# Attention by value with the masked quarter of the diagonal blocks left out, by 64-row products

### Which function is being tuned?

```python
x = x + _L0_attn_ref(_layernorm(x), ...)      # then the experts
x = x + _L1_attn_ref(_layernorm(x), ...)      # then the gated feed-forward part
# layer 0:
scores = jnp.where(causal, scores, jnp.finfo(scores.dtype).min)
probs = jax.nn.softmax(scores, axis=-1)
attn = jnp.einsum('bkgst,btkd->bskgd', probs, vh)
# layer 1:
rel = pos[None, :] - pos[:, None]
bias = jnp.where(rel > 0, NEG_INF, slopes[:, :, None, None] * rel)
attn = jax.nn.softmax(scores + bias[None], axis=-1)
out = jnp.einsum('bkgqs,bksd->bkgqd', attn, v)
```

### Which lines change?

The host exchanges the two halves of 64 tokens in every second token tile, going in and coming out. Keys and queries of an odd tile then lie with their later half first, so that in a diagonal block of an odd tile the masked quarter is the other one. With the even tile's untouched, the 64 key rows that a half of the queries needs alone lie in rows 0 to 63 for the first diagonal block and in rows 64 to 127 for the second. In `pv` the half of the queries that sees all keys of its block takes products of 128 rows and 256 columns (4 heads x 64), the other half takes products of 64 rows and 256 columns, one for each diagonal block in turns, on the lower and on the upper half of the array's rows. Both signals to the readers now come behind the last products. An odd mask and odd distances are made on GpSimd, the former ahead of VectorE's start.

```diff
+        tri_odd = rel[:, P:2 * P]
...
-                        mm3(turned[:, 0, :, :], v_hi[:, v0, :], v_lo[:, v0, :], pt_hi[:, 0, :, :],
-                            pt_lo[:, 0, :, :]).then_inc(s_pv, 1)
+                        low, high = slice(0, P // 2), slice(P // 2, P)
+
+                        mm3(turned[:, 0, :, high], v_hi[:, v0, :], v_lo[:, v0, :], pt_hi[:, 0, :, high],
+                            pt_lo[:, 0, :, high])
                         mm3(turned[:, 1, :, :], v_hi[:, v0, :], v_lo[:, v0, :], pt_hi[:, 1, :, :],
                             pt_lo[:, 1, :, :], stop=False)
-                        mm3(turned[:, 1, :, :], v_hi[:, v1, :], v_lo[:, v1, :], pt_hi[:, 2, :, :],
-                            pt_lo[:, 2, :, :], start=False).then_inc(s_pv, 1)
+                        mm3(turned[:, 1, :, low], v_hi[:, v1, :], v_lo[:, v1, :], pt_hi[:, 2, :, low],
+                            pt_lo[:, 2, :, low], start=False, stop=False)
+                        for v, pt in ((v_lo, pt_hi), (v_hi, pt_lo), (v_hi, pt_hi)):
+                            last = v is v_hi and pt is pt_hi
+                            first_tile = nc.tensor.matmul(turned[:, 0, :, low], v[low, v0, :], pt[low, 0, :, low],
+                                                          start=v is v_lo, stop=last)
+                            second_tile = nc.tensor.matmul(turned[:, 1, :, high], v[high, v1, :], pt[high, 2, :, high],
+                                                           start=False, stop=last)
+                        first_tile.then_inc(s_pv, 1)
+                        second_tile.then_inc(s_pv, 1)
...
+                            see = tri_odd.unsqueeze(1).to_broadcast([P, HEADS, P])
                             ins = nc.vector.tensor_tensor(scores1[:, :, P:SEQ], scores1[:, :, P:SEQ], see, ALU.add)
...
-            dve.wait_ge(s_ident, 2)
+            dve.wait_ge(s_ident, 3)
...
+            odd_mask(pool)
             pool_a(pool)
+            pool.wait_ge(s_exp, 2 * GROUPS * BATCH)
             nc.gpsimd.memset(ones[:, :], 1.0).then_inc(s_const, 1)
...
+            last = odd_distances(pool)
             last.then_inc(s_const, 1)
...
+    def halves_of_odd_tiles_changed(a):
+
+        tiles = np.array(a).reshape(NT, 2, P // 2, D)
+        tiles[1::2] = tiles[1::2, ::-1]
+        return tiles
```

More of the change, by code:

```diff
@@ L1820, in _, with odd_mask @@
             dve_d(dve)
+        half_tile = P // 2
+        def odd_mask(pool):
+            late, early = tri_odd[:, 0:half_tile], tri_odd[:, half_tile:P]
+            pool_link(nc.gpsimd.memset(tri_odd, 0.0))
+            pool_link(nc.gpsimd.affine_select(out=late, in_=late, compare_op=ALU.is_ge, fill=MASKED, base=0,
+                                              pattern=[[-1, half_tile]], channel_multiplier=1))
+            nc.gpsimd.affine_select(out=late, in_=late, compare_op=ALU.is_ge, fill=MASKED, base=half_tile - 1,
+                                    pattern=[[0, half_tile]], channel_multiplier=-1)
+            pool_link(nc.gpsimd.affine_select(out=early, in_=early, compare_op=ALU.is_ge, fill=MASKED,
+                                              base=-half_tile, pattern=[[-1, half_tile]], channel_multiplier=1))
+            nc.gpsimd.affine_select(out=early, in_=early, compare_op=ALU.is_ge, fill=0.0, base=-half_tile,
+                                    pattern=[[0, half_tile]], channel_multiplier=1).then_inc(s_ident, 1)
@@ new lines, in odd_distances @@
+        def odd_distances(pool):
+            before = rel[:, P:2 * P]
+            late, early = rel[:, 2 * P:2 * P + half_tile], rel[:, 2 * P + half_tile:3 * P]
+            steps = ((before, -half_tile, P), (late, 0, half_tile), (early, half_tile, half_tile))
+            for part, base, width in steps:
+                pool_link(nc.gpsimd.iota(part, pattern=[[1, width]], base=base, channel_multiplier=-1,
+                                         allow_small_or_imprecise_dtypes=True))
+            pool_link(nc.gpsimd.affine_select(out=late, in_=late, compare_op=ALU.is_ge, fill=MASKED, base=0,
+                                              pattern=[[-1, half_tile]], channel_multiplier=1))
+            nc.gpsimd.affine_select(out=late, in_=late, compare_op=ALU.is_ge, fill=MASKED, base=half_tile - 1,
+                                    pattern=[[0, half_tile]], channel_multiplier=-1)
+            pool_link(nc.gpsimd.affine_select(out=early, in_=early, compare_op=ALU.is_ge, fill=MASKED,
+                                              base=-half_tile, pattern=[[-1, half_tile]], channel_multiplier=1))
+            pool_link(nc.gpsimd.iota(before[0:half_tile, :], pattern=[[1, P]], base=-P - half_tile,
+                                     channel_multiplier=-1, allow_small_or_imprecise_dtypes=True))
+            return nc.gpsimd.iota(early[0:half_tile, :], pattern=[[1, half_tile]], base=-half_tile,
+                                  channel_multiplier=-1, allow_small_or_imprecise_dtypes=True)
@@ L1835, in _ @@
             pool.wait_ge(s_const, 1)
[L1836 to L1844, removed]
+            first = rel[:, 0:P]
+            pool_link(nc.gpsimd.iota(first, pattern=[[1, P]], base=0, channel_multiplier=-1,
+                                     allow_small_or_imprecise_dtypes=True))
+            pool_link(nc.gpsimd.affine_select(out=first, in_=first, compare_op=ALU.is_ge, fill=MASKED,
+                                              base=0, pattern=[[-1, P]], channel_multiplier=1))
+            last = odd_distances(pool)
             last.then_inc(s_const, 1)
@@ L1893 @@
     arrays = {
-        "x_in": np.asarray(L0_attn_q).reshape(TOK, D),
+        "x_in": halves_of_odd_tiles_changed(L0_attn_q).reshape(TOK, D),
         "w_attn": np.concatenate([attn_tiles(qkv[:nq], qkv[nq:nq + nk], qkv[nq + nk:]),
@@ L1916 @@
     r = run_bass_kernel_spmd(nc, [arrays], core_ids=[0])
-    return r.results[0]["out_dram"].reshape(BATCH, SEQ, D)
+    return halves_of_odd_tiles_changed(r.results[0]["out_dram"]).reshape(BATCH, SEQ, D)
```

### Where does the old version spend its time?

The page is one execution under the profiler, slowest core; times in us unless marked ns, Lnnn a source line. Parts: engine busy times, 40 slices in busy tenths (PEclk is TensorE's granted clock), DMA queues, the critical chain, the costliest instruction groups (busy, mean ns, idle before and its releaser), DMA issues.

```text
span 1707.9 us, 28815 instructions
## 1 busy us (share of the span) xinstructions
PE 1664.2 (97%) x9088; PEld 1413.5 (83%) x9088; DVE 1266.8 (74%) x2349; ACT 900.2 (53%) x2448; POOL 592.0 (35%) x714
## 2 busy tenths in 40 slices
PE   8999999999999998998999999999999998899999
PEld 7888888888888887987888888888888886688887
DVE  5788888788888887534778787877787779755655
ACT  2666566656656645332544555555544455555543
POOL 4425354353536254332213131212222104354442
PEclk9999999999999999999999999999999999999999
DMA  4122222221312221001101011010101002021111
GB/s 154 38 69 68 68 76 72 74 77 58 98 39 96 74 90 63 1 1 32 38 9 54 22 39 31 31 31 31 31 31 31 25 0 87 13 83 59 56 61 50
DMA packets 47711, 87.78 MB, mean 51 GB/s; under 512 B 6576, under 2 KB 6576, under 8 KB 47536
## 3 DMA queue, kind: packets, MB, share of 16 engines
q1 hardware_dynamic: 47664, 87.19, 16.2%
HBM read 77.73 MB, written 9.44 MB: 51 GB/s over the span
## 4 chain that ended last, share of the span: by engine, by line
PE 57%; DVE 5%; ACT 2%; issue 1%; POOL 1%; DVEq 0%; ACTq 0%; POOLq 0%
PE ring L323 11%; PE ring L324 10%; PE ring L325 10%; PE scores L323 4%; PE scores L324 4%; PE scores L325 4%; PE turned L323 3%; PE turned L325 3%; PE turned L324 3%; PE scores L745 2%; PE turned L819 2%; PE turned L785 1%; PE turned L812 1%; ACT p L845 1%; DVE ot_lo L954 1%
## 5 line engine op out<-in xcount | busy, mean ns | idle before, releaser
L323 PE MATMUL ring<-xt_hi,w_lo 128*128 128x512 f32 x640 | 251.0, 392 | 3.7 <-issue 1.4
L324 PE MATMUL ring<-xt_lo,w_hi 128*128 128x512 f32 x640 | 249.7, 390 | 0.0
L325 PE MATMUL ring<-xt_hi,w_hi 128*128 128x512 f32 x640 | 249.1, 389 | 0.0
L588 POOL TENSOR_SCALAR w_hi<-w_raw 128x512 fp32r<-128x512 f32 x96 | 67.5, 703 | 490.8 <-PE turned L806 302.5
L323 PE MATMUL ring<-wd_hi,ot_lo 128*128 128x512 f32 x512 | 206.8, 404 | 13.1 <-DVE ot_lo L954 5.7
L836 ACT CAST pt_hi<-turned 128x512 fp32r<-128x512 f32 x192 | 100.7, 594 | 191.5 <-PE turned L812 186.5
L325 PE MATMUL ring<-wd_hi,ot_hi 128*128 128x512 f32 x512 | 200.8, 392 | 0.0
L324 PE MATMUL ring<-wd_lo,ot_hi 128*128 128x512 f32 x512 | 200.2, 391 | 0.0
L564 ACT ACTIVATE lv_early<-code_early 128x512 f32<-128x512 f32 x224 | 123.6, 649 | 56.2 <-POOL code_early L555 56.2
L323 PEld LDWEIGHTS ring<-xt_hi,w_lo 128*128 128x128 f32 x640 | 120.4, 188 | 28.3 <-issue 3.1
L325 PEld LDWEIGHTS ring<-xt_hi,w_hi 128*128 128x128 f32 x640 | 120.1, 188 | 25.6
(11 more groups left out here) (250 smaller groups left out, 4424.3 us busy)
## 6 DMA issues: line engine op xcount, KB each, us to landing
w_raw<-w_attn_dram SPq DMA_DIRECT2D x96, 256.0 KB, 3.0
wd_raw<-w_dense_dram SPq DMA_DIRECT2D x64, 256.0 KB, 2.6
code_early<-codes_dram SPq DMA_DIRECT2D x28, 256.0 KB, 2.7
absmax_early<-absmax_dram SPq DMA_DIRECT2D x56, 128.0 KB, 2.9
kept_dram<-deq_early SPq DMA_DIRECT2D x28, 256.0 KB, 2.0
stage<-kept_dram SPq DMA_DIRECT2D x28, 256.0 KB, 2.7
code_late<-codes_dram SPq DMA_DIRECT2D x14, 256.0 KB, 2.6
absmax_late<-absmax_dram SPq DMA_DIRECT2D x28, 128.0 KB, 2.9
```

The costliest lines, as they stand in the source:

```text
L323: nc.tensor.matmul(o, l_lo, r_hi, start=start, stop=False)
L324: nc.tensor.matmul(o, l_hi, r_lo, start=False, stop=False)
L325: return nc.tensor.matmul(o, l_hi, r_hi, start=False, stop=stop)
```

### How fast was the old version?

| | |
|---|---|
| median of 3 runs | 1710.33 us (1709.3 to 1710.89) |
| profiled execution, its own time and its span | 1709.63 us, 1707.9 us |
| TensorE busy | 1664.2 us (97%) |
| VectorE, ScalarE, GpSimd busy | 74%, 53%, 35% |
| granted clock of TensorE | 0.996 |
| ScalarE's high part of a value product (`ot_hi`, line 851), one | 616 ns |
| VectorE's low part (`ot_lo`, line 954), one | 687 ns |

### What happened to the run time?

The edit cost 0.51% of the run time.

The changed kernel takes 1717.03 us (median of 6 runs, 1714.8 to 1718.97) beside 1710.01 us for the kernel before on the same chip; the ratio is 1.0051, with a 95% interval of 1.004 to 1.0061. The profiled executions have spans of 1717.3 and 1707.9 us at the same granted clock, 0.996 of full speed, the upper of TensorE's two levels (2.4 GHz).

A forecast was written before the change was run, and what follows sets the result against it. TensorE, busy 97% of the span, was taken to set the pace; 1710 - 18.6 (pairs) + 6.4 (entering and leaving the split array) + 5 (late signal) = 1703 us, range 1692 to 1724.

The forecast's parts named there:

- the 64-row products run side by side in pairs and save 18.6 us: Value products: six 64-row products take 0.36 us as pairs, slot total 1.75 instead of 2.04 us, 0.29 us less in 64 slots.
- The way to slower that the prediction named: Value products: 64-row products follow one another at 0.119 us, 2.11 us per slot, kernel 1725 us; chance of slower 0.32.
- entering and leaving the array divided for 64-row products costs 0.1 us per slot, 6.4 us: Value products: switching to the split array and back adds 0.1 us per slot, 6.4 us in all.
- The comparison that led to the estimate: Eight quarter-column products of 512 columns, 1.00 us, against eight full-width ones, 1.04 us; taken to show that split products overlap.
- the sum of 1.75 us: A slot's value products: three wide 0.68 us, six of 256 columns 0.71 us, six 64-row ones in pairs 0.36 us.
- the late signal costs 5 us in some five last slots: Layer ends: first result announced about 1.07 us later; some five last slots lose about 1 us each, 5 us.
- a 2.7 us projection tile: Work behind most slots' value products, claimed to hide ScalarE's 0.62 and VectorE's 0.69 us after the late signal.
- the preparation is free: Extra mask and distance work on GpSimd falls into its idle time; VectorE's start waits for data anyway; no cost.
- the time does not simply follow the spacing of TensorE's products: Whole kernel: TensorE, busy 97% and idle some 44 us, sets the pace, so time was claimed to follow its product spacing.

### Why was the prediction wrong?

A slot is here one of the 64 turns of attention by value, and a border the change from products of 128 rows to products of 64 rows, or back; a slot has two. The prediction was 1703 us, faster; measured were 1717 us, slower by 0.5% (ratio 1.0051). The time lies in the stated range of 1692 to 1724 us, on the other side of the kernel before.

**The main cause** has two parts, of some 5 and 3 us. First, each stretch of 64-row products has two borders that cost TensorE 0.37 us together, where leaving out the masked quarter saves 0.29 us. With the same products, but the first pair moved ahead so that a slot had four borders, the kernel took 1736.77 us, 0.40 us more per slot of layer 1 than the changed kernel. With the three pairs moved ahead of the last products of 128 rows and the first signal straight behind them, 0.4 us earlier, which removes the second part in layer 1, the kernel was still 0.3% slower than before (1713.25 us beside 1708.38). Second, the signal of the first result, moved behind the last product, delays a chain over ScalarE and VectorE by 0.9 us, and in every second slot of layer 1 that chain frees a bank late and holds TensorE up by 0.27 us; giving the signal earlier takes 3.4 us out of 27 slots of layer 1, and by the ratios to the kernel before, 1.0051 and 1.0032, 0.0019 x 1710 = 3 us out of the whole. With the products of before and both signals on the last of them, the kernel took 1720.07 us beside 1710.06; ScalarE then began 0.14 us later still, and the wait was 0.46 to 0.52 us. The two parts therefore depend on each other and are sizes at the changed kernel, not prices that can be added anywhere.

**That the 64-row products run side by side in pairs and save 18.6 us: borne out as a mechanism.** The two products start within 0.01 us of each other, and the third pair follows the second after 0.12 us. The way to slower that the prediction named, products one after another and 1725 us, did not happen.

**That entering and leaving the array divided for 64-row products costs 0.1 us per slot, 6.4 us: mis-sized, and this is the step that failed.** It is 0.37 us from the starts, 24 us in 64 slots, and by itself turns the gain of 18.6 us into a loss: with 24 in place of 6.4 the prediction's own sum would have been 1720 us. The estimate came from products on a quarter of the columns and took only the 0.14 us by which that stretch was too long inside. The same stretch of the kernel before has more at its edges:

```profile
804.81 0.28 PE L325 MATMUL ring<-w_hi,xt_hi 128*128 128x256 f32 x1
```

Its first product starts at 805.02, 0.21 us after the full product ahead of it instead of 0.12, and the first four transposes behind it are listed with 0.66 us where four such transposes have 0.60 elsewhere. That is about 0.3 us for two borders, an estimate from these rows, and was to be had from the profile. The comparison that led to the estimate also set a distance of starts, 1.00 us, beside a listed duration, 1.04 us; by their starts the eight full-width transposes take 0.87 us. That the products overlap holds all the same.

What a border consists of can be read in the starts. About 0.08 us is a gap before the first product of the other kind. It fits what the Trainium skill, "TensorEngine Tiling (Array Packing)", section Key Properties, says of a change of tiling mode: it drains the engine. No run here shows the draining itself. The other 0.10 us are read as the first weight load, which begins with its own product (319.20 and 319.75 us in the slot shown) and not one product ahead; the next load follows it after 0.11 us. By the Trainium skill, "TensorE: Matmul & The Clock Gate", section LDWEIGHTS, a load of 128 columns takes about 107 ns by its formula, an estimate that agrees with the 0.10 and 0.11 us by which the starts stretch here, though the records list a load with 0.18 or 0.19 us.

**What splitting wide products costs, contained in the sum of 1.75 us: borne out.** Twelve products of 256 columns at 0.119 us take 0.07 us more than six of 512 at 0.227. With all the work kept and only the split made, the value products of a slot of layer 0 took 2.12 us instead of 2.04.

**That the late signal costs 5 us in some five last slots, hidden elsewhere by a 2.7 us projection tile: about the right size for the wrong place.** The waits for that result, 5.7 us in nine, were taken to lie in the last slots; seven of them, 4.0 us, lie in the middle of layer 0, in every fourth slot. In all they went only from 5.7 to 6.3 us. In layer 0 up to its last slots the late signal is hidden, since ScalarE begins its high part at the earliest 2.75 us after the first value product in both kernels. Two of the last slots of layer 0 are 0.55 and 0.36 us longer, and 0.21 and 0.01 us with the first signal given earlier, so the loss there is some 0.7 us. In layer 1 the tile does hide ScalarE's and VectorE's two operations ahead of the output projection. It does not hide the chain behind them, where VectorE does the roots and the scaled keys before it frees the bank for the second output projection; that chain had only 0.2 us to spare. This costs 3.4 us in 27 slots.

**That the preparation is free: borne out.** With the value products of before put back and all the rest of the change kept, the kernel took 1709.94 us beside 1710.82.

How the parts add up: 27 slots of layer 0 are 1.5 us longer and 27 of layer 1 are 5.7 us longer, of which 3.4 us is the signal and 2.3 us the products and borders. The ends of the layers add 1 to 2 us. Layer 0 shows only 1.5 us, where its value products and what follows take 0.11 us more in each slot, 3 us: there the time does not simply follow the spacing of TensorE's products, as the prediction had it. TensorE already waited 0.56 us or a little more for VectorE's low parts in every fourth slot, and these seven waits shrink from 4.0 to 3.0 us. The other 0.5 us stays open; it is less than the scatter of layer 0 from run to run, 1 to 2 us.

### What carries over to other kernels?

Cost a change of the array's division by the starts of the products on both sides of it, the first two on each side included: here two borders cost what three products of 256 columns do, so a short stretch in another division has to save more than that or be longer. Look up in the timeline where waits lie before placing a loss by their sum. Put the signal of a result that others wait for on the last product that writes it, and order the products so that this comes early; an engine that starts 0.9 us late can hold up TensorE some 6 us later, through a buffer that it frees. Where products overlap, a wait shorter than their pipeline does not show as idle time, and only the distance of starts tells it.

### What was not expected of the hardware?

Products on the lower and on the upper half of the rows do not wait for each other in the order of the program: with three lower ones placed ahead of three upper ones, each upper one started 0.01 us after its lower counterpart, the first at 319.00 us while the second lower one started at 319.21, and the six took 0.56 us to the next full product, as in turns. The Trainium skill, "TensorE: Matmul & The Clock Gate", section The mechanism, states that products start and end strictly in program order; this trace differs, and the measurement decides. If so, a signal on the last product in the program need not mean that all products before it are done, where the two halves have unequal work; no run here tests that, and in this kernel each half's last product carries a signal of its own.
